# Folding the first-half value products of an attention kernel: four products with 1,280 columns in place of three with 1,536

## What was changed

The values of an item get a third form, `V_fold`, with the rounded values of the first 64 keys in partitions 0 to 63 and their rests in partitions 64 to 127. `pT_hi` no longer keeps zeros in the lower half of columns 0 to 255; ScalarE copies the upper half there (the twin). One product of 256 columns with `V_fold` then gives hi by hi and lo by hi for the first 64 tokens together. The product with `pT_lo` comes first and still has all 512 columns; the two products with `pT_hi` for the last 64 tokens have 256 columns each, and the folded one, which waits for the twin, ends the item. VectorE writes `V_fold` in two operations for each value piece (32 pieces). `V_fold` lies where `a_f` lies, so the scratch of the absolute sum moves to `trash`, and a wait that guarded it falls away.

```diff
--- before.py
+++ after.py
@@ -248,6 +248,8 @@
         lb_raw = [sb("lb_raw_0", C, at=at_prep + 12 * C), sb("lb_raw_1", C, at=at_hT_lo + 4 * C)]
         bo_bc = sb("bo_bc", C, at=at_prep + 16 * C)
         la_hl = sb("la_hl", 2 * B * KT * R, F32R, at=at_a_f)
+
+        V_fold = sb("V_fold", HB * 2 * P, F32R, at=at_a_f)
         lb_hi = [sb("lb_hi_0", C, F32R, at=at_probs_1), sb("lb_hi_1", C, F32R, at=at_pT + 4 * B * P)]
         lb_lo = [sb("lb_lo_0", C, F32R, at=at_hT_lo + 4 * (3 * B * P + C)), sb("lb_lo_1", C, F32R, at=at_pT + 4 * (B * P + C))]
         angles = sb("angles", 4 * P, at=at_hT_lo + 4 * (2 * B * P + C))
@@ -302,7 +304,7 @@
         s_piece, s_free, s_swap, s_v_hi, s_qk = sem("s_piece"), sem("s_free"), sem("s_swap"), sem("s_v_hi"), sem("s_qk")
         s_S, s_masked, s_max, s_exp, s_inv, s_probs = (sem("s_S"), sem("s_masked"), sem("s_max"), sem("s_exp"),
                                                        sem("s_inv"), sem("s_probs"))
-        s_PT, s_pT_hi, s_pT_lo = sem("s_PT"), sem("s_pT_hi"), sem("s_pT_lo")
+        s_PT, s_pT_hi, s_pT_lo, s_pT_twin = sem("s_PT"), sem("s_pT_hi"), sem("s_pT_lo"), sem("s_pT_twin")
         s_PV, s_oT_hi, s_oT_lo = sem("s_PV"), sem("s_oT_hi"), sem("s_oT_lo")
         s_Y, s_acc = sem("s_Y"), sem("s_acc")
         s_square, s_quad, s_poly, s_abs = (sem("s_square"), sem("s_quad"), sem("s_poly"), sem("s_abs"))
@@ -660,7 +662,7 @@
                     act.wait_ge(s_abs, r)
                 act.copy(hT_v[0][:, :, r, :], from_.rearrange("p (k t) -> p k t", k=KT)).then_inc(s_h2_hi, 1)
                 if r < HB:
-                    scratch = a_f[:, C:2 * C].rearrange("p (k t) -> p k t", k=KT)
+                    scratch = trash[:].rearrange("p (k t) -> p k t", k=KT)
                 else:
                     scratch = pre_v[:, :, r + 1, :] if r < B - 1 else probs[0][:].rearrange("p (k t) -> p k t", k=KT)
                 act.activation(scratch, h2_of(r), ACT.Abs, accum_out=rs[:, r:r + 1]).then_inc(s_abs, 1)
@@ -721,6 +723,9 @@
                     act.copy(pT_hi[0:H64, 0:P], bank(PT_BANK, 0, P)[0:H64])
                     act.copy(pT_hi[0:H64, P:2 * P], bank(PT_BANK, 0, P)[H64:P])
                     act.copy(pT_hi[:, 2 * P:4 * P], bank(PT_BANK, P, 3 * P)).then_inc(s_pT_hi, 1)
+
+                    act.wait_ge(s_pT_hi, n - 1)
+                    act.copy(pT_hi[H64:P, 0:2 * P], pT_hi[0:H64, 0:2 * P].bitcast(F32)).then_inc(s_pT_twin, 1)
                 for kind, u, j in pieces_at(n - 1):
                     if kind == "V":
 
@@ -1017,8 +1022,6 @@
                 if u == 0:
                     dve.wait_ge(s_b1, 16)
                     dve.wait_ge(s_piece, len(PIECES))
-                if u == 4:
-                    dve.wait_ge(s_abs, HB)
                 if u == 6:
                     dve.wait_ge(s_Y, ITEMS)
                 if u >= 8:
@@ -1119,16 +1122,18 @@
 
                         at = slice(j * 2 * P, (j + 1) * 2 * P)
                         dve.wait_ge(s_v_hi, 4 * u + j + 1)
-                        dve.tensor_tensor(V_lo[:, at], bank(NUMBER[kind, u, j] % RING, 0, 2 * P), V_hi[:, at].bitcast(F32),
-                                          ALU.subtract).then_inc(s_free, 1)
+                        from_ = bank(NUMBER[kind, u, j] % RING, 0, 2 * P)
+                        if u > 0:
+                            dve.wait_ge(s_PV, 8 * (u - 1) + 4 + j + 1)
+                        dve.tensor_copy(V_fold[0:H64, at], V_hi[0:H64, at].bitcast(F32))
+                        dve.tensor_tensor(V_fold[H64:P, at], from_[0:H64], V_hi[0:H64, at].bitcast(F32), ALU.subtract)
+                        dve.tensor_tensor(V_lo[:, at], from_, V_hi[:, at].bitcast(F32), ALU.subtract).then_inc(s_free, 1)
                 for j in CONDS_AT.get(n - 1, ()):
                     cond_lo(j)
                 if n == 0:
 
                     dve.wait_ge(s_cond, 8)
-                    for t in (pT_hi, pT_lo):
-                        ins = dve.memset(t[H64:P, 0:2 * P].bitcast(F32), 0.0)
-                    ins.then_inc(s_zero, 1)
+                    dve.memset(pT_lo[H64:P, 0:2 * P].bitcast(F32), 0.0).then_inc(s_zero, 1)
                 ropes = [p for p in pieces_at(n) if p[0] in "QK"]
                 for p in ropes[:1]:
                     rope(*p)
@@ -1499,10 +1504,12 @@
                 if m > 0:
                     pe.wait_ge(s_oT_lo, m)
                 v = v_at(m % 4, group(m) % 2)
-                pe.matmul(bank(PV_BANK), V_hi[:, v], pT_hi[:], start=True, stop=False)
-                pe.matmul(bank(PV_BANK), V_lo[:, v], pT_hi[:], start=False, stop=False)
                 pe.wait_ge(s_pT_lo, m + 1)
-                pe.matmul(bank(PV_BANK), V_hi[:, v], pT_lo[:], start=False, stop=True).then_inc(s_PV, 1)
+                pe.matmul(bank(PV_BANK), V_hi[:, v], pT_lo[:], start=True, stop=False)
+                pe.matmul(bank(PV_BANK, 2 * P, 4 * P), V_hi[:, v], pT_hi[:, 2 * P:4 * P], start=False, stop=False)
+                pe.matmul(bank(PV_BANK, 2 * P, 4 * P), V_lo[:, v], pT_hi[:, 2 * P:4 * P], start=False, stop=False)
+                pe.wait_ge(s_pT_twin, m + 1)
+                pe.matmul(bank(PV_BANK, 0, 2 * P), V_fold[:, v], pT_hi[:, 0:2 * P], start=False, stop=True).then_inc(s_PV, 1)
 
             def gate_products(half):
```

## The computation

```python
q = (x @ Wq).reshape(B, T, H, D).transpose(0, 2, 1, 3)   # H = 32 heads, D = 128, T = 128
k = (x @ Wk).reshape(B, T, G, D).transpose(0, 2, 1, 3)   # G = 8 groups of 4 heads
v = (x @ Wv).reshape(B, T, G, D).transpose(0, 2, 1, 3)
q = _apply_rope(q, cos, sin)
k = _apply_rope(k, cos, sin)
scores = jnp.einsum('bgrtd,bgsd->bgrts', qg, k) * D ** (-0.5)
scores = jnp.where(causal, scores, -jnp.inf)
probs = jax.nn.softmax(scores, axis=-1)
out = jnp.einsum('bgrts,bgsd->bgrtd', probs, v)
...
return out @ Wo + bo
```

## The kernel as it stood

| | before |
|---|---|
| median of 3 runs | 714.99 us (714.97 to 715.93) |
| profiled execution | 714.92 us, its span 713.0 us |
| granted TensorE clock, mean | 0.999 of full speed |
| TensorE (PE) busy | 704.2 us, 99% of the span |
| TensorE weight loads (PEld) | 594.1 us, 83% |
| VectorE (DVE) | 426.2 us, 60% |
| ScalarE (ACT) | 458.2 us, 64% |
| GpSimd (POOL) | 474.9 us, 67% |
| stretch from 300 to 400 us | PE 100.00, DVE 52.41, ACT 62.26, POOL 72.45 us busy, clock 1.00 |
| stretch from 570 to 580 us | PE 9.65, DVE 6.63, ACT 8.94, POOL 7.67 us busy, clock 1.00 |

### Profiler output for the unedited kernel

The page is one execution under the profiler, slowest core; times in us unless marked ns, Lnnn a source line. Parts: engine busy times, 40 slices in busy tenths (PEclk is TensorE's granted clock), DMA queues, the critical chain, the costliest instruction groups (busy, mean ns, idle before and its releaser), DMA issues. The chain is left out here.

```text
span 713.0 us, 12187 instructions
## 1 busy us (share of the span) xinstructions
PE 704.2 (99%) x3675; PEld 594.1 (83%) x3675; DVE 426.2 (60%) x991; ACT 458.2 (64%) x1250; POOL 474.9 (67%) x463
## 2 busy tenths in 40 slices
PE   8999999999999999999999999999999999999998
PEld 6788888888888888888888888888878888787887
DVE  4733655555555555555555567866737765897754
ACT  4656556656666676666566666777766674896553
POOL 4788789668777987796566756867799775730000
PEclk9999999999999999999999999999999999999999
DMA  9625012102221332131111210122133332400101
GB/s 274 167 58 185 0 31 62 58 15 60 75 75 30 88 104 75 34 87 59 31 30 30 61 44 26 51 74 75 30 104 100 110 103 79 142 2 1 59 17 45
DMA packets 52321, 49.08 MB, mean 69 GB/s; under 512 B 4434, under 2 KB 38882, under 8 KB 52258
## 3 DMA queue, kind: packets, MB, share of 16 engines
q1 hardware_dynamic: 50994, 46.39, 21.8%
q10 hardware_dynamic: 752, 1.12, 0.5%
q0 software_dynamic: 512, 0.79, 0.4%
HBM read 45.93 MB, written 2.10 MB: 67 GB/s over the span
## 5 line engine op out<-in xcount | busy, mean ns | idle before, releaser
L748 ACT ACTIVATE probs<-probs,neg_max 128x64 f32<-128x64 f32 (+1 forms) x256 | 93.0, 364 | 135.1 <-DVE neg_max L1115 135.1
L1246 POOL TENSOR_TENSOR W_lo<-raw,W_hi 128x512 fp32r<-128x512 f32 x132 | 170.9, 1315 | 5.1 <-ACT W_hi L580 5.0
L1305 POOL TENSOR_TENSOR probs<-probs,row_inv 128x128 f32<-128x128 f32 (+1 forms) x128 | 62.2, 507 | 127.3 <-DVE row_inv L907 127.3
L1327 PE MATMUL psum<-hT_hi,W_hi 128*128 128x512 f32 x320 | 130.0, 406 | 0.0
L1329 PE MATMUL psum<-hT_hi,W_lo 128*128 128x512 f32 x320 | 125.3, 391 | 0.0
L1328 PE MATMUL psum<-hT_lo,W_hi 128*128 128x512 f32 x320 | 125.1, 391 | 0.0
L1276 POOL TENSOR_TENSOR rot_s<-rot_s,tables 128x512 f32<-128x512 f32 x80 | 103.3, 1292 | 2.6 <-ACT rot_s L622 2.1
L1482 PE MATMUL psum<-W_hi,oT_hi 128*128 128x512 f32 x256 | 100.9, 394 | 0.9 <-ACT oT_hi L705 0.4
L1483 PE MATMUL psum<-W_lo,oT_hi 128*128 128x512 f32 x256 | 100.1, 391 | 0.0
L1080 DVE TENSOR_TENSOR acc<-psum,acc 128x512 f32<-128x512 f32 x64 | 43.9, 686 | 80.4 <-PE psum L1487 80.3
L580 ACT CAST W_hi<-raw 128x512 fp32r<-128x512 f32 x132 | 78.9, 637 | 13.8 <-DMA raw<-in_L_attn_Wq 5.7
(11 more groups left out here) (225 smaller groups left out, 1457.7 us busy)
## 6 DMA issues: line engine op xcount, KB each, us to landing
raw<-in_L_attn_Wq SPq DMA_DIRECT2D x48, 256.0 KB, 2.9
raw<-in_L_attn_Wo SPq DMA_DIRECT2D x48, 256.0 KB, 2.8
raw<-in_L_ffn_w SPq DMA_DIRECT2D x20, 256.0 KB, 2.8
raw<-in_L_attn_Wk SPq DMA_DIRECT2D x12, 256.0 KB, 2.8
raw<-in_L_attn_Wv SPq DMA_DIRECT2D x12, 256.0 KB, 2.9
acc<-in_x SPq DMA_DIRECT2D x4, 512.0 KB, 4.9
out<-acc SPq DMA_DIRECT2D x7, 256.0 KB, 2.0
b_bc<-in_L_ffn_b SPq DMA_DIRECT2D x2, 768.0 KB, 5.7
```

Source lines behind the costliest of these rows:

```text
L748: ins = act.activation(part, part, ACT.Exp, bias=neg_max[:, col:col + 1], accum_out=row_sum[:, col:col + 1])
L1246: pool.tensor_tensor(packed_view(lo, kind), split_view(raw_of(i), kind), packed_view(hi.bitcast(F32), kind), ALU.subtract).then_inc(s_lo, 1)
L1327: pe.matmul(to, s_h, m_h, start=first and i == 0, stop=False)
```

## Timing with the edit

New time over old: 1.0033, so close to no change.

The changed kernel takes 717.6 us (median of 11 runs, 716.21 to 718.99) against 715.24 us before (11 runs, 714.57 to 715.93): ratio 1.0033, 95% interval 1.0025 to 1.004. It is slower by 2.4 us, where 709.6 us was predicted.

A forecast was written before the change was run, and what follows sets the result against it. TensorE, busy 100.00 of the 100 us from 300 to 400 us, was taken to bound the kernel where the change acts. Terms of -6.0 + 0.4 + 0.2 = -5.4 us gave 709.6 us, range 707.5 to 712.5 us.

The forecast's parts named there:

- TensorE's saving: Attention steps: an item's value products take 0.585 us, 0.09 to 0.095 us less than before; about 6.0 us over 64 items.
- The sum: Whole kernel: -6.0 + 0.4 + 0.2 = -5.4 us, giving 709.6 us.
- short steps near 575 us: Steps where ScalarE is nearly full: they may lose a few tenths more, entered as 0.2 us.
- the last item: Its first product must wait for the rests, which ended at 618.42 us against its start at 617.82: about 0.4 us lost.
- VectorE's two new operations: VectorE gets two small operations for each of 32 pieces; no size was given.
- the predicted bound of 0.37 us: Twin on ScalarE: each copy takes at most 0.37 us, some 25 to 35 us over the kernel with its wait.
- the way to a slower kernel: The twin holds back every item's softmax chain by 0.37 us, and TensorE with it: about 733 us; chance of slower 0.03.

## Afterwards

### Why the prediction was wrong

The prediction had TensorE's saving nearly right: it expected 0.09 to 0.095 us for each of the 64 items (pairs of a head group and a batch), 6.0 us in all, and 0.11 us was measured over the first 50. With TensorE's part of the change alone, four products with 1,280 columns in the new order, the kernel took 709.96 us against 715.35 us.

It failed in the next step, the price of the added work on the other engines. The sum had 0.2 us for short steps near 575 us, where it thought of ScalarE, and 0.4 us for the last item, which now waits for the rests of the probabilities (`pT_lo`). VectorE's two new operations for each of 32 value pieces were named, but had no term. In the profiled execution TensorE gave back 6.0 us from item 50 to item 58 and another 3.6 us at the last item, more than the 5.5 us it had gained by item 50.

**The main cause** is the work that the change puts into VectorE's queue. Without the two operations that write `V_fold`, and so with wrong numbers for the first 64 tokens, the kernel took 712.08 us, 5.5 us less than the changed one, and it lost next to nothing at items 51 to 58. These operations stand ahead of the reciprocals that GpSimd waits for and of the addition that frees TensorE's output bank. Up to about 470 us there is room for that. Over the next four value pieces VectorE's reciprocals lose 1.4 us of their lead on the kernel before, while TensorE keeps its own; without the two operations they lose nothing. Near 518 us this delay cannot be made up, because GpSimd is busy without a pause for 15 us, and it goes on through the weight buffers, the DMA and ScalarE's queue to a TensorE wait of 1.78 us. Near 578 us there is no room either, because the step is only about 5 us long, and TensorE waits 1.65 us.

Most of this return, 3.4 us, is also had when only the stretching of one of the two operations is taken away, that of the copy from SBUF to SBUF. The copy takes 274 ns at best, but up to 1,675 ns when it meets a GpSimd operation: all 17 copies that took over 276 ns ended 0.14 to 0.15 us after a GpSimd instruction that was under way when they began. With the copy reading PSUM its 32 executions took 403 to 417 ns and the kernel 714.24 us, with all else as in the change. That took 2.8 us off the loss near 578 us, of which a fall of the clock (below) is 1.6 us, but only 0.7 us off the 2.4 us lost near 518 us. The rest of that loss comes from the mere length of VectorE's queue. The Trainium skill, page "SBUF — State Buffer", section "Who interferes with whom", states that a VectorE copy can enter a mode that takes the port pair shared with GpSimd, and that whichever starts first holds it for the whole instruction. These traces agree, by the 17 copies. They agree also where it says that a VectorE operation with at most one SBUF input, outside such a mode, does not contend: the second operation, with one input in PSUM, took 417 to 421 ns in all 32 cases.

**The second cause** is the twin in ScalarE's queue, the copy of the upper half of `pT_hi` into its lower half. Its 64 executions took 0.40 us each, a little over the predicted bound of 0.37 us, and nearly all of that was free up to the last item. Without the twin, and so without part of the result, the kernel took 714.12 us, 3.5 us less, and TensorE's loss at the last item fell from 3.6 to 0.8 us. There the delay made a VectorE product of two SBUF tensors start 0.30 us after GpSimd's split of weights instead of 0.26 us before it. It took 1.54 us instead of 0.72, and two later operations that read two SBUF tensors each took 1.71 and 1.77 us instead of 1.01 and 1.09 us. TensorE then waited 1.52 us for an addition and 2.00 us for the rests of the last item. The same section of the Trainium skill has this rule too, for a VectorE instruction with two SBUF inputs against a GpSimd one that reads SBUF. The product of 1.54 us and the two later operations agree with it. The prediction took the last item's loss from the distance of two rows of before, as if the rests would end when they did before, and did not ask what a shift of 0.4 us would do to VectorE's and GpSimd's overlap.

**The clock** made both worse. Behind the waits near 578 us and near 621 us TensorE went on at the lower level (1.2 in place of 2.4 GHz) for 3.4 us. Twelve output products took 4.42 us instead of 2.84 us, so one dip costs 1.6 us. Not every such wait brings a dip. The only one of the changed kernel's eleven runs with a mean clock of 1.000 took 716.21 us, 1.4 us less than the median, and still 1.0 us more than before. So the dips are a consequence of the waits and not the whole loss.

Two other reasons were tested and fell. That weights and GpSimd would in any case set the pace of the late steps is refuted by the 709.96 us with neither the twin nor the folded values. That the new order of the products costs time is refuted by the kernel before with the new order alone, which took 715.04 us against 715.12 us, and by the changed kernel with the old order, which took 719.59 us. The order brings a wait of 0.6 us at the last item's first product, near the predicted 0.4 us, but none of it reached the end of the kernel before. Why the changed kernel is 2 us slower still with the old order stays open.

The prediction named added work that turns into TensorE waits as the way to a slower kernel, but only for the twin, and as a delay in every item, 733 us in all. It came in three places of 64 items, two of them by VectorE's operations, which no rival of the prediction had, and a slower kernel was given a chance of 0.03.

### What to carry to other kernels

A saving on an engine that is busy 99% of the time holds only as long as the others keep up with its new pace. Before work is added to their queues, look not at their mean share but at the shortest steps, at long stretches without a pause on any of them, and at the last item, and ask what stands behind the new operation in its queue. A copy on VectorE that GpSimd may meet is better read from PSUM, if the data still lie there: here that was worth 3.4 us without any less work.

### What was not expected of the hardware

- A VectorE copy of 64x256 from SBUF to SBUF took 274 to 276 ns in 15 of 32 cases. In the other 17 it took up to 1,675 ns and ended 0.14 to 0.15 us after the GpSimd instruction that it met. The same copy from PSUM took 403 to 417 ns.
- A shift of under 0.6 us in who comes first, VectorE or GpSimd, doubled one VectorE product (0.72 to 1.54 us). With two later operations that were longer too, by 0.7 us each, it led to 3.5 us of TensorE waits.
- TensorE's clock fell to half for 3.4 us behind waits of 0.88 and 1.65 us, and again behind waits of 1.52 and 2.00 us. It did not fall in the profiled run with the copy reading PSUM, although that had waits of 1.5 and 2.0 us before the last item too. So the same waits can pass with a dip or without, and what decides it stays open.
